# Gated cross-attention block: pair scales from half-width products, three small operations on GpSimd, a fused first-head minimum, and a new order of groups 0 and 1

## The diff under test

1. The row of RMS scales has to be spread over the partitions in two orders. Before, DVE first copied it into a paired order on one partition (`pair_scale_row`), then PE spread both orders and DVE added 1 to all (`scales`). Now PE takes the paired order straight from the row, in four products of 64 outputs each, and this half has its own semaphore; the copies of the context wait only for that half.
2. POOL, not DVE, adds the two products of the rotated keys, makes the mask biases and gates `b2`.
3. In groups with a fixed number (0, 1, 6 and 7), the first head's masked scores and their minimum are one instruction, as those of the other heads were; before, and still in the loop, they are two with a wait between them.
4. The order of the work in `fill` is new on PE, ACT, DVE and POOL, and the number of `keep_warm` products falls from 25 to 11. `VW_ON_POOL` is empty, so the code for it does nothing.

```diff
-            def pair_scale_row():
-                dve.wait_ge(rows_in, 32)
-                dve.tensor_copy(scale_pairs.rearrange("o k h q -> o h k q"),
-                                scale_row.rearrange("o (q k h) -> o h k q", k=KD, h=2)).then_inc(rows_paired, 1)
-
-            def scales():
+            def pair_scales():
+                dve.wait_ge(pairs_spread, 1)
+                dve.tensor_scalar(scale1[:, 0:KD], ps_m[0][:, 0:KD], 1.0, None, ALU.add).then_inc(pair_scale_set, 1)
+
+            def row_scales():
                 dve.wait_ge(rows_spread, 1)
-                dve.tensor_scalar(scale1[:], ps_m[1][:, 0:4 * KD].rearrange("p (k j) -> p k j", j=2)[:, :, 0], 1.0, None,
-                                  ALU.add).then_inc(scale1_set, 1)
+                dve.tensor_scalar(scale1[:, KD:2 * KD], ps_m[1][:, 0:KD], 1.0, None, ALU.add).then_inc(scale1_set, 1)
...
-            def spread_scales():
+            def spread_pairs():
                 pe.wait_ge(const_set, 2)
                 pe.wait_ge(rows_in, 32)
-                pe.wait_ge(rows_paired, 1)
                 for k in range(KD):
-                    pe.matmul(ps_m[1][:, 2 * k:2 * k + 2],
-                              scale_pairs[:, k].rearrange("o h q -> o (h q)"), ones_sb[0:1, 0:2],
-                              start=True, stop=True)
+                    for half in range(2):
+                        rows = scale_row.rearrange("o (q k h) -> o k h q", k=KD, h=2)[:, k, half]
+                        m = pe.matmul(ps_m[0][C * half:C * (half + 1), k:k + 1], rows, ones_sb[0:1, 0:1],
+                                      start=True, stop=True)
+                m.then_inc(pairs_spread, 1)
...
             def copy_context(k):
                 if k == 0:
-                    act.wait_ge(scale1_set, 1)
+                    act.wait_ge(pair_scale_set, 1)
...
# on POOL; DVE had the same work as two additions of 128x320 (keys), mask_biases and gate_b2
+            def add_rotated_keys():
+                pool.wait_ge(k_products_done, 4)
+                a, b = (k[:].rearrange("p t (o j) c -> p t o (j c)", o=1).to_broadcast([P, CT, 2, C])
+                        for k in (k_a, k_b))
+                pool.tensor_tensor(k_rot, a, b, ALU.add).then_inc(k_rotated, 1)
+
+            def mask_biases():
+                pool.wait_ge(mask_in, 16)
+                pool.tensor_scalar(mask_bias[:], mask_u8[:], MASK_FILL, -MASK_FILL, ALU.mult,
+                                  ALU.add).then_inc(mask_f_set, 1)
...
# mask_and_min on DVE
                 sn, least = s_neg[t % 2], s_min[t % 2]
+                if isinstance(s.i, int):
+                    for h in range(H):
+                        m = dve.tensor_tensor_reduce(
+                            sn[:, h, :], ps_s[h // 2][:, S * (h % 2):S * (h % 2 + 1)], mask_now[:],
+                            1.0, 3.4e38, ALU.add, ALU.min, least[:, h:h + 1])
+                    m.then_inc(s_masked, 1)
+                    return
                 dve.tensor_tensor(sn[:, 0, :], ps_s[0][:, 0:S], mask_now[:], ALU.add).then_inc(s_first, 1)
...
# the start of fill on PE
                 keep_warm(5)
-                spread_scales()
-                keep_warm(5)
+                spread_pairs()
+                spread_rows()
                 context_tail_T()
                 context_T(0)
                 context_T(1)
                 keep_warm(2)
                 x_T(BEFORE, 0)
+                k_products()
                 x_T(BEFORE, 1)
                 sum_wq()
-                k_products()
-                tail_norms()
                 v_products(0)
-                v_products(1)
-                keep_warm(4, ps_s[1])
-                q_first(BEFORE)
                 keep_warm(4, ps_s[1])
                 k_T()
+                q_first(BEFORE)
+                tail_norms()
                 q(FIRST, 1)
-                keep_warm(5)
+                q(FIRST, 2)
+                v_products(1)
                 q_T(FIRST, 0)
...
# the start of fill on DVE up to the first masked scores
-                pair_scale_row()
-                scales()
                 tail_ids_and_blocks()
+                pair_scales()
                 context_sums()
+                row_scales()
...
-                mask_biases()
...
# on ACT: the gates' tanh and the change of table come behind the context's copies; in both
# groups the rounding, subtracting and transposing of p, tail and vw stand in a new order
```

More of the change, by code:

```diff
@@ L156, in flamingo_block @@
         wv_twice = of_prob[3].take(2 * KD * C).rearrange("p (k a c) -> p k a c", k=KD, a=2)
+        vw_wide = [x1n[:].rearrange("p t d -> p (t d)")[:, GT * j:GT * (j + 1)] for j in range(2)]
         wkv = of_x1n.take(2 * KD * C).rearrange("p (j k c) -> p j k c", j=2, k=KD)
         scale_row = q_cos[1][0:1, :]
-        scale_pairs = q_sin[1][0:1, :].rearrange("o (k h q) -> o k h q", k=KD, h=2)
         k_rot = of_x1n.take(CT * P).rearrange("p (t j c) -> p t j c", t=CT, j=2)
@@ L204, in flamingo_block @@
             sem(n) for n in ("k_filled", "k_products_done", "k_rotated", "kT_filled", "kk_hi_set", "kk_set"))
-        v_filled, v_hi_set, v_set, v_tail_set, vw_filled, vw_hi_set, vw_set = (
-            sem(n) for n in ("v_filled", "v_hi_set", "v_set", "v_tail_set", "vw_filled", "vw_hi_set", "vw_set"))
+        v_filled, v_hi_set, v_set, v_tail_set, vw_filled, vw_hi_set, vw_set, vw_pool_set = (
+            sem(n) for n in ("v_filled", "v_hi_set", "v_set", "v_tail_set", "vw_filled", "vw_hi_set", "vw_set",
+                             "vw_pool_set"))
         w_summed, w_total, w_scaled, w_thr_set, w_low_set, w_set, b2_set, mask_f_set, mask_now_set = (
@@ L316, in flamingo_block, with vw_pooled @@
         V_PARTS = ((slice(0, B * P), ps_m[1][:]), (slice(B * P, CT * P), ps_h[0][:, KD * P:KD * P + P]))
+        def vw_pooled(n):
+            return sum(m < n for m in VW_ON_POOL)
         def vw_gate(b, h):
@@ L415, in tail_values, with vw_rest @@
                                      v_T[:, B * P:].rearrange("p (b j) -> p b j", b=B)).then_inc(v_tail_set, 1)
+            def vw_rest(n):
+                k = VW_ON_POOL.index(n)
+                pool.wait_ge(vw_hi_set, n + 1)
+                hi, cols = vw_slot(vw_hi, *VW[n])
+                pool.tensor_tensor(vw_slot(vw_lo, *VW[n])[0], vw_wide[k % 2][:, cols], hi,
+                                   ALU.subtract).then_inc(vw_pool_set, 1)
             def w_low_piece(n):
@@ L493, in fill @@
                 normalise(SECOND, 3)
+                add_b2(SECOND)
                 rstd1(SECOND)
@@ L591, in vw_rounded @@
                 dst, cols = vw_slot(vw_hi, *VW[n])
+                if n in VW_ON_POOL:
+                    k = VW_ON_POOL.index(n)
+                    if k >= 2:
+                        act.wait_ge(vw_pool_set, k - 1)
+                    nc.scalar.activation(vw_wide[k % 2][:, cols], h_bank(n)[:, cols], ACT.Copy, scale=vw_gate(*VW[n]))
                 nc.scalar.activation(dst, h_bank(n)[:, cols], ACT.Copy, scale=vw_gate(*VW[n])).then_inc(vw_hi_set, 1)
@@ L613, in norm2 @@
                     act.wait_ge(ln2_shift, s.i)
+                    if s is SECOND:
+                        act.wait_ge(vw_pool_set, len(VW_ON_POOL))
                     for t in range(NT):
@@ L682, in fill @@
                 v_rounded(0)
+                kk_rounded()
+                sum_weights(0)
+                q_hi(FIRST, 0)
                 v_rounded(1)
-                kk_rounded()
-                q_hi(FIRST, 0)
-                sum_weights(0)
+                x_hi(FIRST, 0)
                 q_hi(FIRST, 1)
                 sum_weights(1)
+                x_hi(FIRST, 1)
                 vw_rounded(0)
-                x_hi(FIRST, 0)
-                x_hi(FIRST, 1)
                 exps(FIRST, 0)
-                vw_rounded(1)
@@ L708, in fill @@
-                vw_rounded(5)
+                p_hi(FIRST, 0)
+                vw_rounded(3)
+                q_hi(SECOND, 0)
+                vw_rounded(4)
+                exps(FIRST, 2)
+                tail_hi(FIRST, 0)
+                tail_hi(FIRST, 1)
+                exps(FIRST, 3)
+                q_hi(SECOND, 1)
+                vw_rounded(5)
+                p_hi(FIRST, 1)
+                vw_rounded(6)
+                p_hi(FIRST, 2)
+                vw_rounded(7)
+                tail_hi(FIRST, 2)
@@ L709, in fill @@
+                exps(SECOND, 0)
+                p_hi(FIRST, 3)
                 q_hi(SECOND, 2)
[L710 to L713, removed]
+                vw_rounded(8)
+                exps(SECOND, 1)
                 tail_hi(FIRST, 3)
[L715 to L718, removed]
                 p_hi(SECOND, 0)
+                tail_hi(SECOND, 0)
@@ L847, in rotate_k @@
                                       ALU.mult).then_inc(k_products_done, 1)
[L848 to L851, removed]
             def v_rest(n):
@@ L1077, in fill @@
                 wq_rest()
-                rotate_k()
+                gate_norms()
```

(135 more changed lines are left out.)

164 lines of the change are left out of this document (65 added, 99 removed), and 6 rows, old and new, of the table FILL_T.

## What the kernel has to compute

```python
def _rmsnorm(x, scale):
    var = jnp.mean(jnp.square(x), axis=-1, keepdims=True)
    return x * jax.lax.rsqrt(var + 1e-06) * (1 + scale)
...
xn, mn = _rmsnorm(x, rms_scale), _rmsnorm(mem_seq, rms_scale)      # x here is layernorm(x)
q = jnp.einsum('BTD,NDH->BTNH', xn, q_w)
kv = jnp.einsum('BSD,cKDH->cBSKH', mn, kv_w)
q = _apply_rope(q, q_pos) * HEAD_DIM ** (-0.5)
k = _apply_rope(k, k_pos)
logits = jnp.einsum('BTKGH,BSKH->BKGTS', q, k)
masked = jnp.where(mem_mask[:, None, None, None, :], logits, MASK_FILL)
probs = jax.nn.softmax(masked, axis=-1)
enc = jnp.einsum('BKGTS,BSKH->BTKGH', probs, v)
attention = jnp.einsum('BTNH,NHD->BTD', enc, out_w)
...
x = x + jnp.tanh(g_xattn[0]) * attention(layernorm(x), ctx)
h = gelu(layernorm(x) @ ternary(W1).T + b1)                        # ternary: round(w / mean|w|), cut to -1, 0, 1
x = x + jnp.tanh(g_ffn[0]) * (h @ ternary(W2).T + b2)
```

## Where the time went without the edit

| | |
|---|---|
| median of 3 runs | 316.05 us (315.62 to 316.06) |
| the profiled execution | 316.32 us, span 314.5 us |
| PE busy | 299.4 us (95%) |
| DVE busy | 252.8 us (80%) |
| ACT busy | 233.9 us (74%) |
| POOL busy | 127.7 us (41%) |

### Profiler output for the unedited kernel

How to read it: one execution, slowest core, us unless ns; L and a number is a source line. 1 busy time by engine, 2 the same in 40 slices (tenths; PEclk the granted TensorE clock), 3 DMA queues, 4 the chain that set the end, 5 groups by cost and what they waited for, 6 DMA issues and landing times.

```text
span 314.5 us, 6809 instructions
## 1 busy us (share of the span) xinstructions
PE 299.4 (95%) x2143; PEld 277.2 (88%) x2143; DVE 252.8 (80%) x823; ACT 233.9 (74%) x601; POOL 127.7 (41%) x149
## 2 busy tenths in 40 slices
PE   4998799978999999999999999999999999999996
PEld 4987679876899899998999899989998899889886
DVE  2599999998998699868898789779986898567443
ACT  1457785888869894989587977888589959784581
POOL 7241687876043332363146205432334313611300
PEclk9999999999999999999999999999999999999999
DMA  7980000020021002010011002100201000200101
GB/s 216 231 269 1 1 2 0 6 65 0 3 67 53 17 2 67 4 67 2 19 48 50 17 0 67 50 17 0 70 33 37 0 2 1 69 0 1 69 0 67
DMA packets 12281, 13.27 MB, mean 42 GB/s; under 512 B 823, under 2 KB 11696, under 8 KB 12256
## 3 DMA queue, kind: packets, MB, share of 16 engines
q1 hardware_dynamic: 11452, 12.29, 12.2%
q0 software_dynamic: 96, 0.21, 0.6%
q10 hardware_dynamic: 708, 0.46, 0.5%
HBM read 8.76 MB, written 4.19 MB: 41 GB/s over the span
## 4 chain that ended last, share of the span: by engine, by line
PE 83%; DVE 10%; issue 2%; ACT 2%; DMA 1%; POOL 0%; ACTq 0%; DVEq 0%
PE ps_m L1262 22%; PE ps_h L1262 20%; PE ps_m L1487 17%; PE ps_s L1262 8%; PE ps_t L1270 4%; PE ps_t L1435 4%; PE ps_t L1411 2%; PE ps_t L1507 1%; PE ps_m L1507 1%; PE ps_h L1276 1%; PE ps_t L1443 1%; DVE s_neg L999 1%; DMA gate_row<-in_gates 1%; DVE vw_lo L890 1%; ACT hT_hi L658 1%
## 5 line engine op out<-in xcount | busy, mean ns | idle before, releaser
L457 POOL TENSOR_TENSOR prob<-prob,p_inv 128x512 f32<-128x512 f32 x32 | 33.8, 1055 | 63.9 <-DVE p_inv L1008 63.9
L1053 DVE TENSOR_TENSOR hT_lo<-h_all,hT_hi 128x512 fp32r<-128x512 f32 x64 | 42.2, 686 | 18.4 <-ACT hT_hi L658 18.3
L1262 PE MATMUL ps_h<-x1nT_hi,w_tern 128*128 128x512 f32 x128 | 54.3, 425 | 2.3 <-ACT hT_hi L658 2.1
L1487 PE MATMUL ps_m<-w_tern,hT_hi 128*128 128x256 f32 x224 | 55.3, 287 | 0.0
L624 ACT ACTIVATE prob<-s_neg,s_min 128x154 f32<-128x154 f32 x128 | 52.5, 415 | 1.8 <-DVE s_min L1003 1.8
L1487 PE MATMUL ps_m<-w_tern,hT_lo 128*128 128x256 f32 x224 | 53.6, 279 | 0.0
L433 POOL TENSOR_TENSOR q_cos<-q_cos,q_sin 128x256 f32<-128x256 f32 x32 | 23.6, 736 | 69.0 <-DVE q_sin L966 68.2
L1262 PE MATMUL ps_h<-x1nT_lo,w_tern 128*128 128x512 f32 x128 | 50.5, 395 | 0.0
L658 ACT ACTIVATE h_all<-ps_h,b_sb 128x512 f32<-128x512 f32 x64 | 44.3, 692 | 8.1 <-PE ps_h L1262 6.9
L1262 PE MATMUL ps_m<-vw_hi,pT_hi 128*128 128x256 f32 (+1 forms) x160 | 45.5, 284 | 0.0
L1262 PE MATMUL ps_m<-vw_hi,pT_lo 128*128 128x256 f32 (+1 forms) x160 | 44.8, 280 | 0.0
(11 more groups left out here) (160 smaller groups left out, 789.7 us busy)
## 6 DMA issues: line engine op xcount, KB each, us to landing
x_sb<-in_x SPq DMA_DIRECT2D x8, 512.0 KB, 3.5
out_x<-x_both SPq DMA_DIRECT2D x8, 384.0 KB, 2.5
h_all<-in_w1t SPq DMA_DIRECT2D x1, 1024.0 KB, 11.0
w_raw<-in_w2t SPq DMA_DIRECT2D x1, 1024.0 KB, 13.4
out_x<-x_both SPq DMA_DIRECT2D x8, 128.0 KB, 1.7
x_both<-in_ctx_main SPq DMA_DIRECT2D x1, 512.0 KB
wo_raw<-in_wo SPq DMA_DIRECT2D x2, 256.0 KB, 8.6
x_both<-in_wq ACTq DMA_DIRECT2D x1, 256.0 KB, 6.4
```

The lines of the kernel that those rows point to most:

```text
L457: pool.tensor_tensor(main, main, inv.to_broadcast([P, H, P]), ALU.mult)
L1053: dve.tensor_tensor(hT_lo[:, c, :], h_act[c % 4][:], hT_hi[:, c, :], ALU.subtract).then_inc(h_split, 1)
L1262: m = pe.matmul(dst, lhs, rhs, start=(n == 0), stop=(n == len(pairs) - 1))
L1487: m = pe.matmul(dst, a[:, c, P * t:P * (t + 1)], w[:, c, :], start=(c == 0 and a is hT_hi), stop=(c == NF - 1 and a is hT_lo))
```

## Forecast, written ahead of the run

The prediction took PE as almost always busy after the first 90 us, with DVE the limit between 20 and 45 us. Gains of 2, 1.5 and 0.5 us summed to 4 us: 312.0 us, range 309.0 to 315.2 us.

## Measured

Faster: a run takes 2.3% less time than it did.

| | before | after |
|---|---|---|
| median | 316.02 us (4 runs) | 308.64 us (4 runs, 307.92 to 309.37) |
| ratio | | 0.9769, 95% interval 0.9739 to 0.9799 |
| span of the profiled execution | 314.5 us | 307.4 us |
| PE / DVE / ACT / POOL busy | 299.4 / 252.8 / 233.9 / 127.7 us | 295.4 / 243.2 / 234.3 / 131.1 us |

The way was right, the size was not. Where some executions of a kernel took over 1.5% longer than its fastest, its median leaves them out: one of seven with the new order and the old operations, two of seven with the earlier gating of the tail norms.

What follows compares the result with a forecast made beforehand.

Steps and rivals of the forecast that it cites:

- The way: Whole kernel: the change makes it faster by over 0.2%, with a chance of 0.80.
- The start: Chain before the context's transposes: dropping the pair-row copy and five of ten warming products wins 2 of 3.1 us.
- The doubt that the transfers might hold the context anyhow: At the start: context, x and the tables must land too, so only 2 of 3.1 us were counted.
- DVE's relief: Between 20 and 45 us: moved key additions, mask biases and fused minima take some 5 us off DVE; 1.5 us counted.
- the stretch where the prediction had DVE as the limit: Between 20 and 45 us: DVE limits, being busy for 9.93 of 10 us from 30 to 40 us.
- I count 0.5 us won: From 60 to 70 us: PE lacks 1.9 us behind a full DVE; the new order may win or lose, 0.5 us counted.
- The strongest way to the other side: POOL's in-order queue delays first scores, new order opens waits between 60 and 90 us: 317 us; chance of slower 0.11.

## Review

### Why the prediction had the way right and the size wrong

**The main cause.** The time fell by 7.4 us because PE starts useful work earlier and waits less ahead of the loop, and this comes in three parts of nearly the same size. They can be read from kernels that were changed step by step: 316.1 us before; 313.5 us with all the new operations in the old order (2.6 us); 311.2 us when besides the ten warming passes ahead of the context's transposes are left out and one instruction of DVE no longer stands still beside POOL (2.3 us); 308.6 us with the rest of the new order (2.6 us, after what the fall of the clock took back).

**The start: right, too small.** The prediction counted 2 us for the copy of the pair row and half of the ten warming passes. The change takes out all ten of these passes: five calls are ten rows in the profile. The copy alone, put back on the kernel after, costs 1.4 us, and the ten passes alone, taken from the kernel before, 1.9 us, together 3.3 us. The context's transposes start 3.3 us earlier as well (7.82 against 11.13 us), but there the passes make 2.3 us of it and the copy with its spread 1.0 us, so the two sums agree in part by luck. The prediction took the copy's 1.87 us for its price. It was mostly a stand-still: whenever the rows land, the copy ends 0.14 us after POOL's zeroing of 128x2048 elements, which the kernel after still has, with no copy beside it. No run moved the zeroing. The doubt that the transfers might hold the context anyhow was unfounded: with the passes left out, the transposes began without a wait.

**DVE's relief: near in sum, by luck, and wrong in its parts.** 1.5 us were predicted. The new operations in the old order gained 2.6 us, and without the copy's 1.4 us that leaves 1.2 us. But the mask biases stood at 17.8 us, ahead of the stretch where the prediction had DVE as the limit, and the largest item, the key additions (3.01 us of DVE), brings nothing in the new order: with the additions back on DVE the kernel after takes 308.75 us. 2.1 of the 3.01 us were a stand-still beside POOL's 2.37 us subtraction, and the row's mean of two instructions hid that one took 2.6 and the other 0.48 us. Moving that subtraction by two items in the kernel before already brings 0.85 us. In the old order the additions' move to POOL passed most of the stand-still on: DVE's copy of the mask then takes 1.60 instead of 0.24 us beside the same subtraction. The fused minimum seems to count (1.2 us by the medians when taken back), and the mask and gating may (0.8 us, not settled).

**The step that failed: "I count 0.5 us won" between 60 and 70 us.** In this place the prediction took the 1.9 us that PE idled and gave the new order a quarter of it. The new operations in the old order took 313.5 us, 4.8 us more than the kernel after. Without the 1.9 us of the warming passes, which the prediction counted at the start, the new order is worth 2.9 us; by its measured parts it is 3.5 us: 0.86 us for the end of one stand-still (a DVE instruction of 128x4 elements, the shift of the second norm, beside POOL's normalising) and 2.6 us for the rest. The lead of the new kernel is 3.6 us at the scores of tile 1 of group 1 and 6.9 us at the transposes of the normalised rows some 16 us later. PE's idle time in one stretch was no bound on what the order could win: from 30 to 50 us PE was busy for 17.4 us before and for all 20 us after, with 149 passes instead of 123, so work had been moved into gaps ahead of the stretch that the prediction took. That is read from the traces; no run shows it apart.

**What of the order could not be divided.** Three exchanges picked from the trace (DVE's shift ahead of an inverse, a subtraction of DVE four items earlier, an attention product of PE ahead of scores) brought, on the kernel before, 0.9 us faster, 2.1 us slower and 1.3 us slower, and nothing together. Which items carry the 2.6 us of the rest stays open. The trace names one candidate that was not tried alone: in the 311.2 us kernel the copy of the mask still stands still for 1.36 us on the chain, and in the kernel after it does not.

**What the prediction did not see: the clock.** In the new order PE idled for 3.1 of the 10 us up to 30 us (1.0 us before), and its granted clock fell to 0.83 in the 10 us that followed. Five warming calls in the one wait of 1.3 us kept it at 1.00 and brought the time to 307.33 us, 1.3 us less. So the change gave part of its gain back there. More warming products elsewhere did not do the same: with all 14 calls that the change leaves out put back where they had stood, the clock still fell in three of five executions, to 0.83 from 30 to 40 us in the profiled one. The strongest way to the other side, late keys and biases on POOL, did not come: the keys are added 3.4 us after POOL had become free.

### What to carry to other kernels

Look at the shortest and longest of a group before pricing it: an instruction of 0.5 us that shows 2.6 us once is standing still beside something, and moving the other engine's work may bring as much as moving the instruction away. Where a group has one instruction only, compare runs: a copy that ends at the same time however late its input lands is held by something else, and its length is no price. Moving an item away can also pass the stand-still on to the next one, so look at what the other engine meets afterwards. Products that only keep the clock up gained 1.3 us here in a wait and cost 1.9 us of their 2.3 us on the chain, so put them into the waits that the profile names. Single exchanges could not judge this order, which is tuned for four engines together: one of them moved a collision to a dearer place and cost 2.1 us.

### What the runs showed of the hardware that was not expected

- Several kinds of DVE instructions with all their inputs in SBUF stood still for nearly as long as a POOL instruction beside them: an addition 2.6 instead of 0.49 us beside 2.37 us of POOL, a shift of 128x4 elements 1.00 instead of 0.16 us beside 1.04 us, a ternary piece 2.48 instead of 0.74 us beside 2.35 us. It is not only instructions with two inputs: a plain copy of 128x154 elements took 1.60 instead of 0.24 us beside a subtraction of 2.38 us, and the copy of 256 elements on one partition ended 0.14 us after POOL's zeroing in ten of ten kernels. DVE's instructions that read one input from PSUM kept their times: in the kernel after the query products of 128x256 took 0.48 us beside the subtraction of 2.36 us, and 0.48 us elsewhere. So did the norm's statistics, which read SBUF alone: with the subtraction moved in the kernel before, four of 128x256 elements took 1.40 us partly beside it, and 1.40 us without.
- In the first 12 us of both kernels PE's passes took twice as long as later, although the column of the granted clock shows 1.00 there. In the kernel after four warming passes took 0.85 us at 10.23 us (0.21 us each), and eight took 0.89 us at 17.68 us (0.11 us each). The Trainium skill (TensorE: Matmul & The Clock Gate, section "What's actually happening") says that the throttled state is the default and activity releases it; the lengths of the passes agree with that, the column does not, and no run here settles which is right.
- One and the same kernel can fall on either side of the change of clock. With the key additions on DVE one of four executions kept 1.00 and took 307.33 us; the other three had 0.994 over the span and took 308.22 to 309.33 us.
